# Pairing the attention-value matmuls of two heads by column position on TensorE

### What does this kernel compute?

```python
xn = _layernorm(x)
# attention
Q, K = _rope(Q, K)                      # (b, 32, t, 64), (b, 8, t, 64)
K = jnp.repeat(K, G, axis=1); V = jnp.repeat(V, G, axis=1)
scores = jnp.einsum('bhqd,bhkd->bhqk', Q, K) / np.sqrt(HD)
w = jax.nn.softmax(scores, axis=-1)
attn = jnp.einsum('bhqk,bhkd->bhqd', w, V)
x = x + attn_out @ Wo.T + bo + (silu(xn @ Wg.T) * (xn @ Wu.T)) @ Wd.T
```

### What was edited?

Head a's values lose the 65th column and become a 64-column matmul at column position 0, next to head b's at column position 64. Head a's sums get a matmul of their own with a single column of ones, at column position 64, followed by head b's at position 0. A step so has four matmuls behind the exponential where it had three, in the order a, b, sums a, sums b. The accumulators of head a are cleared by a third memset for each pair, and all four matmuls add to what is there.

```diff
-        bmemset = em.emit("vector", lambda v: v.memset(pavb[64:128, :], 0.0))
+        em.emit("vector", lambda v: v.memset(pavb[64:128, :], 0.0))
+        bmemset = em.emit("vector", lambda v: v.memset(pava[0:65, :], 0.0))
...
             if first and h == 0:
-                w_av.append(prev_evac)
-            av_a[(c, h)] = em.emit("tensor", (lambda c, p, h, first, last, pt_a: lambda t: t.matmul(
-                pava[0:65, 512 * h:512 * (h + 1)],
-                v_all[:, VST * c + 65 * (2 * p):VST * c + 65 * (2 * p) + 65],
-                pt_a, start=first, stop=last))(c, p, h, first, last, pt_a),
-                waits=w_av, inc=None)
-            w_b = [bmemset] if (first and h == 0) else []
+                w_av += [prev_evac, bmemset]
+            em.emit("tensor", (lambda c, p, h, pt_a: lambda t: t.matmul(
+                pava[0:64, 512 * h:512 * (h + 1)],
+                v_all[:, VST * c + 65 * (2 * p):VST * c + 65 * (2 * p) + 64],
+                pt_a, start=False, stop=False, skip_group_check=True,
+                tile_position=(0, 0)))(c, p, h, pt_a), waits=w_av)
             em.emit("tensor", (lambda c, p, h, pt_b: lambda t: t.matmul(
                 pavb[64:128, 512 * h:512 * (h + 1)],
                 v_all[:, VST * c + 65 * (2 * p + 1):VST * c + 65 * (2 * p + 1) + 64],
-                pt_b, start=False, stop=False, skip_group_check=True))(c, p, h, pt_b),
-                waits=w_b)
+                pt_b, start=False, stop=False, skip_group_check=True,
+                tile_position=(0, 64)))(c, p, h, pt_b))
+            em.emit("tensor", (lambda c, h, pt_a: lambda t: t.matmul(
+                pava[64:65, 512 * h:512 * (h + 1)], ones_bf[:, 0:1],
+                pt_a, start=False, stop=False, skip_group_check=True,
+                tile_position=(0, 64)))(c, h, pt_a))
             av_b[(c, h)] = em.emit("tensor", (lambda c, h, pt_b: lambda t: t.matmul(
                 pavb[0:1, 512 * h:512 * (h + 1)], ones_bf[:, 0:1],
-                pt_b, start=False, stop=False, skip_group_check=True))(c, h, pt_b),
-                inc=S_PE)
+                pt_b, start=False, stop=False, skip_group_check=True,
+                tile_position=(0, 0)))(c, h, pt_b), inc=S_PE)
```

More of the change, by code:

```diff
@@ L466, in AV @@
             par = c % 2
-            first, last = (c == 0), (c == NKCH - 1)
+            first = (c == 0)
             pt_a = ptab[:, 2048 * par + 1024 * h:2048 * par + 1024 * h + 512]
@@ L498, in build_nc @@
         prev_pair_exp = {h: exp_ab[(NKCH - 1, h)] for h in range(2)}
-        av_a_final = av_a[(NKCH - 1, 1)]
         q1 = em.emit("vector", lambda v: v.reciprocal(rz_sb[0:1, 0:TOK], pava[64:65, :]),
```

### What does the profiler show before the change?

One profiled execution on the slowest core, in us unless ns is written; L12 is line 12 of the kernel. 1 busy time (PEld: TensorE's weight loads), 2 busy tenths in 40 slices (PEclk: granted clock), 3 DMA queues, 4 the chain that ended last, 5 costly groups with the idle time before them and its releaser, 6 DMA issues.

```text
span 4605.4 us, 37074 instructions; the slowest of 8 cores (4571.0 to 4605.4 us)
## 1 busy us (share of the span) xinstructions
PE 3588.0 (78%) x13728; PEld 1286.6 (28%) x13898; DVE 902.3 (20%) x1009; ACT 1373.2 (30%) x1612; POOL 225.1 (5%) x428
## 2 busy tenths in 40 slices
PE   3646555555788888778888888589998976999899
PEld 0212111111222222222222222134443432444344
DVE  3243333333111111222111111220110002101000
ACT  1111111111466666666666666400000000000000
POOL 0000000000000000000000000011110000111000
PEclk9878766666888888888888888789999997999999
DMA  5242433343000000000000000279998877999897
GB/s 105 41 91 47 73 82 83 81 85 83 15 0 1 0 0 0 0 0 0 1 0 0 0 1 0 50 137 153 152 153 153 159 144 142 154 152 152 150 165 142
DMA packets 95342, 340.12 MB, mean 74 GB/s; under 512 B 10784, under 2 KB 10816, under 8 KB 90688
## 3 DMA queue, kind: packets, MB, share of 16 engines
q0 software_dynamic: 60608, 274.81, 36.2%
q1 hardware_dynamic: 34560, 62.93, 4.8%
HBM read 604.07 MB, written 8.39 MB: 133 GB/s over the span
## 4 chain that ended last, share of the span: by engine, by line
PE 68%; DVE 14%; DMA 13%; issue 3%; ACT 2%; DVEq 0%; POOL 0%; another core or an unknown queue 0%; ACTq 0%; SPq 0%; POOLq 0%
PE pb L605 9%; PE pb L595 9%; PE pb L479 8%; PE pb L473 7%; PE pb L484 7%; PE pb L448 7%; DMA wo_sb<-wo_t 6%; PE pb L304 6%; PE pb L642 6%; DMA xf_sb<-x_t 3%; PE pb L356 3%; DVE rz_sb L500 2%; DVE rz_sb L502 2%; PE pb L637 2%; DMA xf<-x_t 1%
## 5 line engine op out<-in xcount | busy, mean ns | idle before, releaser
L460 ACT ACTIVATE ptab<-pb,negb_sb 128x1024 bf16<-128x1024 f32 x1024 | 1135.8, 1114 | 584.7 <-PE pb L448 584.7
L595 PE MATMUL pb<-xt,wg_sb 128*128 128x512 bf16 x2008 | 471.0, 382 | 101.2 <-DVE xt L576 57.5
L605 PE MATMUL pb<-xt,wu_sb 128*128 128x512 bf16 x2006 | 463.2, 381 | 2.8 <-DMA wu_sb<-wu_t 0.4
L642 PE MATMUL pb<-gated,wd_sb 128*128 128x512 bf16 x2009 | 445.2, 379 | 2.1
L479 PE MATMUL pb<-ptab,v_all 128*64 128x512 bf16 x1024 | 423.8, 414 | 28.8 <-DVE pb L432 28.8
L611 ACT ACTIVATE silu_sb<-pb 128x512 bf16<-128x512 f32 x128 | 76.5, 597 | 1184.5 <-PE pb L595 1184.5
L473 PE MATMUL pb<-ptab,v_all 128*65 128x512 bf16 x1024 | 425.0, 415 | 5.3 <-DVE attn_sb L519 5.3
L448 PE MATMUL pb<-qt_all,kt_all 64*128 64x512 bf16 x2048 | 413.4, 403 | 16.8 <-ACT ptab L460 16.2
L484 PE MATMUL pb<-ptab,ones_bf 128*1 128x512 bf16 x1024 | 394.3, 385 | 0.0
L500 DVE RECIPROCAL rz_sb<-pb 1x1024 f32<-1x1024 f32 x16 | 104.8, 6552 | 1348.8 <-PE pb L484 1348.8
L304 PE MATMUL pb<-xt_sb,wk_sb 128*128 128x512 bf16 x496 | 199.5, 533 | 212.9 <-DVE xt_sb L285 212.5
(11 more groups left out here) (97 smaller groups left out, 1955.7 us busy)
## 6 DMA issues: line engine op xcount, KB each, us to landing
wg_sb<-wg_t POOLq DMA_DIRECT2D x128, 512.0 KB, 6.6
wu_sb<-wu_t POOLq DMA_DIRECT2D x128, 512.0 KB, 6.7
wd_sb<-wd_t POOLq DMA_DIRECT2D x32, 2048.0 KB, 16.0
xf_sb<-x_t SPq DMA_DIRECT2D x128, 256.0 KB, 2.7
xt_sb<-x_t POOLq DMA_DIRECT2D x32, 512.0 KB, 12.8
wk_sb<-wk_t POOLq DMA_DIRECT2D x32, 512.0 KB, 6.3
wq_sb<-wq_t POOLq DMA_DIRECT2D x32, 512.0 KB, 5.1
wo_sb<-wo_t POOLq DMA_DIRECT2D x32, 512.0 KB, 19.7
```

What stands on the lines that cost most here:

```text
L460: exp_ab[(c, h)] = em.emit("scalar", (lambda par, h: lambda s: s.activation(ptab[:, 2048 * par + 1024 * h:2048 * par + 1024 * (h + 1)], ps ...
L595: mg = em.emit("tensor", (lambda par, dc: lambda t: t.matmul(pg[par][:, :], wg_sb[:, 2048 * par + 128 * dc:2048 * par + 128 * (dc + 1)], x ...
L605: mu_ = em.emit("tensor", (lambda par, dc: lambda t: t.matmul(pu[par][:, :], wu_sb[:, 2048 * par + 128 * dc:2048 * par + 128 * (dc + 1)], ...
L642: mm = em.emit("tensor", (lambda par, hc: lambda t: t.matmul(pres[par][:, :], wd_sb[:, 8192 * par + 128 * hc:8192 * par + 128 * (hc + 1)], ...
```

### How fast was the old version?

| | |
|---|---|
| time, median of 3 runs | 4611.67 us (4601.84 to 4841.14) |
| profiled execution, its own time | 4606.96 us |
| its span, slowest core (core 2) | 4605.4 us |
| PE busy | 3588.0 us (78%) |
| ACT busy | 1373.2 us (30%) |
| DVE busy | 902.3 us (20%) |
| exponentials (L460, ACT), 1024 of 1114 ns | 1135.8 us busy, 584.7 us idle before them, ended by PE L448 |
| score matmuls (L448), 2048 of 403 ns | 413.4 us |
| values of head a (L473), 1024 of 415 ns | 425.0 us |
| values of head b (L479), 1024 of 414 ns | 423.8 us |
| sums of head b (L484), 1024 of 385 ns | 394.3 us |
| chain that ended last, by line | L479 8%, L473 7%, L484 7%, L448 7% |

### What did the forecast say?

TensorE bounds attention steps before the change, ScalarE after it. Saving 245 us, less about 20 us for the third memset, gives about 225 us off 4611.67 us: 4385 us predicted, range 4345 to 4465 us.

### Did it help?

Run time went down by 6.0%.

The changed kernel takes 4339.68 us (median of 9 runs, 4327.82 to 4603.02) where the kernel before took 4612.83 us (median of 10 runs in the same comparison): ratio 0.9401, 95% interval 0.9381 to 0.942, 273 us less. The profiled execution took 4338.07 us, with a span of 4336.5 us on core 3; that of the kernel before took 4606.96 us.

A forecast was written before the change was run, and what follows sets the result against it.

The forecast's parts named there:

- The evidence taken from the trace of before: Between pairs of heads, the broadcast at columns 0 to 63 starts 0.40 us into the 1.08 us one at columns 64 to 127.
- TensorE's three slots: Inside a pair of heads, a step on TensorE goes from four slots, 1.30 us, to three, about 0.97 us.
- ScalarE becoming the limit: In each attention step the exponentials then set the time, 1.06 us with a little stall, saving 0.24 us x 1024 = 245 us.
- The doubt that the pitch might be 1.12 us: Lesser doubt: exponentials take 1.12 us a step, without overlap; the gain would be about 165 us, the kernel 4450 us.
- The cost of the third memset: Before a pair's first value matmul: 0.91 us and a 0.36 us gap, times 16, about 20 us lost.
- The steps at the slow clock: Slow-clock steps at the start of each pair also lose a slot, a few us in all.
- The feared opposite: Matmuls of 128 rows don't overlap by column halves: five slots, 1.62 us a step, about 4960 us; slower by over 2%: 0.10.
- The doubt that TensorE's idling would cost clock: TensorE idling a little in each step could cost clock; thought unlikely, no size given.

### Why was the prediction right in its mechanism and low in its gain?

The prediction was 4385 us with a range of 4345 to 4465 us; 4339.68 us came, 5 us under the range. The gain was forecast as about 225 us and was 273 us.

**Main cause: two matmuls on different column halves of TensorE run at once.** Before the change each of the 1024 attention steps had four slots on TensorE one after the other (the two scores together, head a's values, head b's values, head b's sums) and took 1.30 us. After it, the two value matmuls start together, the two sums start together, a step takes 1.00 us, and attention as a whole went from 1719.3 to 1446.6 us, 272.7 us less. With the same matmuls in the same order but each pair put on one half of the columns, the step took 1.40 us and the kernel 4730.99 us, slower than before the change; with the values alone on one half it took 1.18 us and 4519.73 us. In that last kernel the two sums stood at columns 64 and 96, in one half, and still started together, at 2001.65 us, so matmuls of one output column need no half each. The Trainium skill says the same in TensorEngine Tiling (Array Packing), Tiling Modes, Key Properties: different tiles can load weights and multiply in parallel. By that rule the trace of the changed kernel agrees, with both value matmuls starting at 2000.42 us.

**The evidence taken from the trace of before held.** That column halves overlap was read off the small matmuls between two pairs that spread the reciprocals over 64 partitions, one starting 0.40 us into another of 1.08 us though both read partition 0. The value matmuls read all 128 partitions, and overlapped too, from their start.

**TensorE's three slots were right.** The prediction put a step of three slots (scores, both values, both sums) at 0.97 us; with exponentials cut from 1024 to 896 columns, so that ScalarE no longer held it up, the step fell to 0.97 us.

**ScalarE becoming the limit was right, its pitch was not, and this is the step that failed.** The pitch is the time from the start of one exponential to the start of the next. The prediction read three exponentials in 3.12 us as "1.04 us each" and then took "1.06 us" for a step "with a little stall". But exponentials that follow each other overlap, so 3.12 us holds two pitches and one full duration: (3.12 - 1.11) / 2 = 1.005 us. The step measured 1.00 us, with no stall. The term was therefore sized as 0.24 us x 1024 = 245 us and is (1.298 - 1.005) x 1024 = 300 us, 55 us more. The two steps are from the starts of score matmuls: 39 steps from 1440.32 to 1490.96 us before, 31 steps from 1980.01 to 2011.18 us after. The same row, read rightly, would have given a forecast of about 4330 us. The doubt that the pitch might be 1.12 us, with no overlap at all, erred further the same way.

**The cost of the third memset was right in kind and slightly low.** It was put at 0.91 + 0.36 us for each of 16 pairs, about 20 us, all on the path. With one memset less attention got 24.3 us shorter. The value matmuls wait for the memset in 15 of the 16 pairs (in the first they follow the scores), which at 1.27 us is 19 us. The other 5 us go with TensorE's clock: with three memsets the granted clock rose from 0.50 to 1.00, that is from 1.2 to 2.4 GHz, 4.75 to 5.75 us after the first value matmul of each of the 15 pairs; with two it rose after 3.25 to 3.75 us in seven of them, and these pairs gained 1.8 to 2.5 us each, the others 0.8 to 1.4 us. Why it rose earlier in those seven is open.

**The steps at the slow clock lost a slot, as the prediction said.** At a granted clock of 0.50 a step took 2.18 us before (exponentials at 1433.18 and 1435.36 us) and 1.63 us after (1405.59 and 1407.22 us). The prediction called this "a few us in all" and added nothing for it; nor does the sum below, which counts these steps like the others.

**The sum with measured terms** is 300 - 24 = 276 us against 272.7 us in attention. The remaining 3 us, 0.2 us a pair, were not traced; nor were the 3.8 us by which the rest of the span differs.

**The feared opposite did not occur.** If matmuls over 128 rows had not overlapped, the prediction expected five slots of 0.32 us and 4960 us. Even without overlap that is too long: with both pairs on one half of the columns the second matmul, of the same shape on the same columns, started 0.22 to 0.24 us after the first and not 0.32 us, and the kernel took 4731 us. The doubt that TensorE's idling would cost clock did not come true either: inside a pair, from 1440 to 1450 us, the granted clock is 1.00 after the change.

### What carries over to other kernels?

Matmuls with at most 64 output partitions that stand next to each other in a stream are worth placing on different column halves, so long as their accumulators can lie in different partitions: two such matmuls over 128 rows took one slot of 0.34 us, and this paid although it took one more matmul a step and one more memset a pair. The gain ends where the next engine sets the pace, here ScalarE at 1.00 us. Before forecasting such a gain, look up the next engine's own pitch, and take it from a run of n instructions as (time - one duration) / (n - 1), not as time / n. Clearing costs by instruction here, not by partition (0.91 us for 1, 64, 65 or 128 partitions of 1024 columns), so adjacent clears that stand before the first matmul should be merged; one memset less for each pair shortened attention by 24.3 us.

### What was not expected of the hardware?

- **A matmul after a change of shape starts about 0.1 us later.** With both pairs on one column half, a matmul after one of the same shape on the same columns starts 0.22 to 0.24 us after it (2000.28 to 2000.52, 2000.83 to 2001.05 us), while every start after a change of shape is 0.31 to 0.32 us off (1999.96 to 2000.28, 2000.52 to 2000.83, 2001.05 to 2001.36 us). Two matmuls of the same shape on different columns start together, so it is not the change of place that costs. The Trainium skill (TensorEngine Tiling (Array Packing), Tiling Modes, Key Properties) states that changing the tiling mode drains TensorE. By that rule the trace agrees; that the 0.1 us is the time of draining, no run shows. Each of the four slots of a step began with such a change before, and each of the three still does.
- **The mean duration of an activation can hide its pitch.** In the kernel after, the exponentials' mean is 1228 ns, longer than the 1114 ns before, while one starts every 1.00 us: a record begins while the one before still runs. A longer mean is here the sign of a fuller engine, not of slower work.
